# Slotted max units, key blocks in pairs, work moved from VectorE to GpSimd, and another tail in an attention block on 8 cores

## The chip, the cores and the metric

The kernel runs on all 8 NeuronCores of one Trainium2 chip, in two dies of four cores. Every core runs the same program on its own data, and no core waits for another. The metric is the time of the slowest core in microseconds of the device. Engines are named as in the profile: PE (TensorE) with its weight loads PEld, DVE (VectorE), ACT (ScalarE), POOL (GpSimd) and SP (SyncE, whose queue issues the DMAs).

## The reference

```python
x = x + attention(layernorm(x), Wq, bq, Wk, bk, Wv, bv, Wo, bo)   # 32 heads of 16, causal, softmax
x = x + experts(layernorm(x), router_w, router_b, A, Bm)
# attention: x is (2, 1024, 512)
scores = einsum('bhqd,bhkd->bhqk', q, k) / sqrt(16); masked above the diagonal; softmax; @ v; @ Wo.T + bo
# experts: 8 of rank 16, the two of the highest probability for each token
probs = softmax(flat @ router_w.T + router_b); topv, topi = top_k(probs, 2); gates = topv / sum(topv)
h = einsum('nd,erd->ner', flat, A); out = einsum('ner,eor->no', h * w[:, :, None], Bm) * 0.5
```

## The kernel before, in words

Four cores share one batch element of 1024 tokens. A core owns 256 query tokens, 32 of each block of 128, and computes K and V of all 1024. The 32 heads lie in four tiles of eight. Q and K are cut into three bf16 parts each, and the products of parts that matter are stacked along the contraction: 96 rows for the bare scores, then 8 mask rows and 2 rows that carry minus the row maximum of the query, so that a score product comes out ready for the exponential.

*Start.* SP loads x in eight tiles of 128 tokens and the weights. For each tile DVE takes the moments (L689, L691), POOL the inverse deviation (`inverse_deviation`, L488, L490), and either DVE (tiles 0 to 3) or ACT (tiles 4 to 7, which need a shift from DVE, `shift`, L696) normalises it. PE transposes it (L924), ACT copies the high part (`xT_high`, L542) and DVE takes the rest (`xT_low`, L702). Weights are cut the same way, with the low part on POOL (`weight_low`, L497, `wv_low`, L502).

*Projections* (`project`, L1018 to L1025): 20 units in the order of `PROJ`, each of 12 passes. For every unit of Q or K ("cut") ACT writes part 1 and 2, DVE the rest and part 3 (`rest_1`, L803, `part_3`, L810), and SP moves the parts into the stacks (`move_parts`). DVE and POOL work through written orders: `CUT_AFTER` names the weight pieces that are cut after a unit.

*Max units.* The row maximum needs the bare scores of all keys first. A "max unit" is one head, 128 queries and 512 keys: one product of 512 columns into a bank of a ring of three (L963), and one DVE instruction that takes the maximum, with the causal strip added on the diagonal (L757) or without (L760). There are 24 for each tile. When a tile's units are done, DVE cuts the maxima in two bf16 parts (`max_parts`), PE transposes them (L968, the item "max rows"), DVE copies them (L795), and SP writes them as two rows into the stack of Q (`load_max_rows`, L362).

*Rounds.* Round t handles tile t in two groups of four heads. A step is one group and one key block of 128: `scores_T` (L1050, four products, in the queries from the diagonal on), the exponential on ACT (L651), the mask of the diagonal on POOL (L526), and `pv` (L1065): four products, each for one head into its own 32 output partitions. Key block kb leaves 256 - 32 kb queries. PV lags three steps behind and is done for two steps together on odd steps. The last round goes by 128 queries. `ring_schedule` spreads the other ring items over the steps: the max units of tiles 1 to 3 (20 of tile 1 lie in the projections), the transposes of finished outputs ("out", L974) and of normalised attention ("att", L981). An item waits for its ring bank, and PE runs in its written order, so a late item holds all behind it.

*Last round and tail.* Wo (L1073) in four products of 512 columns for each 128 rows, residual and second layer norm (`second_norm`, L849), transposes of x2 (L1091), means of the down weights in four products (`means_of_down`, L1083), `centre_down`, the experts' down product with the router's eight columns (L1100), the router on DVE (`router`, L868 to L885), a transpose of the gated activations (L1106), the copy on ACT (L667), the up products (L1111), and the final addition (`finish`, L893). Rows 0 to 127 ride in the last round, rows 128 to 255 make the tail.

## Time and profile before

| | us |
|---|---|
| times of three runs | 163.26, 163.25, 162.69 |
| median | 163.25 |
| profiled execution, its own time | 163.25 |
| its span on the slowest core (core 7) | 161.2 |
| spans of the eight cores | 160.1 to 161.2 |
| PE busy | 143.5 |
| DVE busy | 111.0 |
| ACT busy | 78.5 |
| POOL busy | 46.1 |

The span runs from the first to the last instruction of a core; the execution's own time has 2.05 us more around it. Busy time is the sum of an engine's instructions without overlap. PE's instructions are pipelined and their ends modelled, so a busy PE is not PE at its peak: what counts is how far one group of matmuls moves the start of the next. Both dies have a median span of 160.7 us.

### The profile page before, as it was taken

How to read it: one execution, taken by the hardware profiler on the slowest of the kernel's cores; microseconds unless marked ns; L12 is line 12 of the kernel's file. 1: busy time of each engine (PE TensorE's matmuls, PEld its weight loads, DVE VectorE, ACT ScalarE, POOL GpSimd, SP SyncE). 2: the span in 40 equal slices, each digit the busy share in tenths (PEclk: the TensorE clock that was granted, in tenths of full speed). 3: DMA queues.
4: the chain of work that ended last, by engine and by line, in shares of the span. 5: the costliest groups of instructions: out<-in, count | busy, mean ns of one | idle time of the engine just before them, and what ended most of it. 6: DMA issues, size and time to landing. Idle time of an engine off the chain costs nothing.

```text
span 161.2 us, 3546 instructions; the slowest of 8 cores (160.1 to 161.2 us)
## 1 busy us (share of the span) xinstructions
PE 143.5 (89%) x1328; PEld 98.0 (61%) x1328; DVE 111.0 (69%) x295; ACT 78.5 (49%) x152; POOL 46.1 (29%) x110
## 2 busy tenths in 40 slices
PE   0379999999999999997999999999996999997833
PEld 0369868887567766663566656466654866674521
DVE  3898776663998969878999897979894221225452
ACT  3136887843104334123577485848673366573210
POOL 4475936720003301100042323222225220231100
PEclk9999999999999999999999999999999599999975
DMA  4799866547983444264654696000000000000003
GB/s 136 209 311 294 269 179 176 150 131 212 247 215 85 96 120 67 47 188 124 161 67 52 159 212 240 1 6 0 4 0 6 2 4 0 0 4 0 0 8 123
DMA packets 15892, 17.35 MB, mean 108 GB/s; under 512 B 2620, under 2 KB 12348, under 8 KB 15620
## 3 DMA queue, kind: packets, MB, share of 16 engines
q1 hardware_dynamic: 15876, 17.14, 40.2%
q8 instruction: 10, 0.16, 0.4%
q14 instruction: 6, 0.05, 0.1%
HBM read 7.93 MB, written 0.52 MB: 52 GB/s over the span
## 4 chain that ended last, share of the span: by engine, by line
PE 74%; DVE 9%; ACT 6%; DMA 5%; issue 2%; POOL 1%; SPq 1%; DVEq 0%; ACTq 0%
PE banks L963 13%; PE banks L1018 12%; PE banks L1065 12%; PE banks L1050 9%; PE banks L1022 9%; PE banks L1073 5%; DMA ks<-in_x 4%; PE banks L1025 4%; DVE junk L757 2%; PE banks L974 2%; PE banks L1111 2%; DVE mx L760 2%; ACT xh L537 1%; PE banks L924 1%; PE banks L1100 1%
## 5 line engine op out<-in xcount | busy, mean ns | idle before, releaser
L651 ACT ACTIVATE pt<-banks 128x512 f32<-128x512 f32 (+3 forms) x72 | 40.3, 601 | 22.5 <-PE banks L1050 22.4
L757 DVE CUSTOM_DVE_ANT_0 junk<-banks,strip 128x512 bf16<-128x512 f32 x64 | 42.6, 685 | 5.9 <-PE banks L963 5.8
L963 PE MATMUL banks<-ks,qs 96*128 96x512 bf16 x96 | 36.3, 387 | 1.3 <-DVE mx L760 0.8
L526 POOL TENSOR_SCALAR_AFFINE_SELECT pt<-pt 32x128 f32<-32x128 f32 x64 | 19.9, 316 | 58.5 <-ACT pt L651 57.8
L1050 PE MATMUL banks<-qs,ks 106*128 106x128 bf16 (+7 forms) x288 | 27.2, 220 | 0.9 <-DMA qs<-mt 0.7
L1050 PEld LDWEIGHTS banks<-qs,ks 106*128 106x128 bf16 x288 | 20.7, 99 | 10.8 <-issue 3.7
L1065 PE MATMUL banks<-pt,vg 128*32 128x128 f32 (+7 forms) x576 | 23.9, 283 | 1.1 <-POOL pt L526 1.1
L760 DVE TENSOR_REDUCE mx<-banks 128x1 f32<-128x512 f32 x32 | 22.0, 687 | 0.5 <-PE banks L963 0.2
L497 POOL TENSOR_TENSOR w_lo<-ks,w_hi 128x512 fp32r<-128x512 f32 x8 | 10.3, 1286 | 29.8 <-ACT w_hi L551 29.8
L963 PEld LDWEIGHTS banks<-ks,qs 96*128 96x128 bf16 x96 | 9.3, 97 | 15.6 <-DVE mx L757 5.3
L1065 PEld LDWEIGHTS banks<-pt,vg 128*32 128x32 f32 x576 | 13.3, 111 | 7.6 <-issue 2.3
L577 ACT ACTIVATE vg<-banks 128x512 f32<-128x512 f32 x8 | 4.8, 599 | 20.3 <-PE banks L1018 20.3
L924 PE MATMUL banks<-ident,xh 128*128 128x128 f32 x32 | 6.8, 358 | 6.5 <-DVE xh L713 6.5
L803 DVE SCALAR_TENSOR_TENSOR rest<-banks,bias_qk,split 128x512 f32<-128x512 f32 (+1 forms) x12 | 7.9, 658 | 6.7 <-ACT split L567 6.7
L1022 PE MATMUL banks<-xT_hi,w_hi 128*128 128x512 f32 (+1 forms) x36 | 10.9, 425 | 1.5 <-ACT xT_hi L542 1.5
L567 ACT ACTIVATE split<-banks,bias_qk 128x512 bf16<-128x512 f32 (+1 forms) x12 | 7.3, 612 | 8.8 <-PE banks L1022 5.9
L1018 PE MATMUL banks<-wv_hi,xT_lo 128*128 128x512 f32 x32 | 11.2, 457 | 0.0
L1018 PE MATMUL banks<-wv_lo,xT_hi 128*128 128x512 f32 x32 | 11.1, 461 | 0.0
L1018 PE MATMUL banks<-wv_hi,xT_hi 128*128 128x512 f32 x32 | 10.8, 453 | 0.0
L1022 PE MATMUL banks<-xT_lo,w_hi 128*128 128x512 f32 (+1 forms) x36 | 10.2, 402 | 0.0
L1022 PE MATMUL banks<-xT_hi,w_lo 128*128 128x512 f32 (+1 forms) x36 | 9.9, 393 | 0.0
L810 DVE TENSOR_TENSOR split<-rest,split 128x512 bf16<-128x512 f32 (+1 forms) x12 | 7.9, 654 | 2.8 <-ACT split L573 2.6
(95 smaller groups left out, 188.3 us busy)
## 6 DMA issues: line engine op xcount, KB each, us to landing
ks<-split SPq DMA_DIRECT2D x48, 128.0 KB, 2.4
ks<-in_x SPq DMA_DIRECT2D x8, 256.0 KB, 6.5
qs<-split SPq DMA_DIRECT2D x24, 64.0 KB, 2.0
ks<-in_wk SPq DMA_DIRECT2D x4, 256.0 KB, 6.8
ks<-in_wq SPq DMA_DIRECT2D x4, 256.0 KB, 5.7
ks<-in_wv SPq DMA_DIRECT2D x1, 1024.0 KB, 9.9
wo_sb<-in_wo SPq DMA_DIRECT2D x1, 1024.0 KB, 9.3
xq_sb<-in_xq SPq DMA_DIRECT2D x2, 256.0 KB, 4.0
```

What stands on the lines that cost most here:

```text
L497: pool.tensor_tensor(out=w_lo[:, at, :], in0=w_stage[:, at, :], in1=w_hi[:, at, :].bitcast(F32), op=ALU.subtract).then_inc(s_wlo, 1)
L526: pool.affine_select(out=blk, in_=blk, compare_op=ALU.is_ge, fill=0.0, base=0, pattern=[[0, HG], [1, OWN]], channel_multiplier=-1).then_in ...
L651: act.activation(dst, src, ACT.Exp, scale=Q_SCALE).then_inc(s_exp, 1)
L757: dve.tensor_tensor_reduce(junk[:, AT[x] % RING, :], ring_bank(x), strip[:, :], 1.0, LOW, ALU.add, ALU.max, dst).then_inc(s_emptied, 1)
L760: dve.tensor_reduce(dst, ring_bank(x), AX.X, ALU.max).then_inc(s_emptied, 1)
L924: m = pe.transpose(banks[:, bank, k * P:(k + 1) * P], src[:, k * P:(k + 1) * P], ident[:, :])
L963: pe.matmul(bank, qs[0:TERMS, t, j, i * P:(i + 1) * P], ks(t)[0:TERMS, j, c * CH:(c + 1) * CH], start=True, stop=True).then_inc(s_filled, 1)
L1018: m = pe.matmul(bank, xT[:, k, t * P:(t + 1) * P], (wv_hi, wv_lo)[b][:, k, :], start=start, stop=stop)
L1022: m = pe.matmul(bank[:, c0:c1], w, xT[:, k, c * CH + c0:c * CH + c1], start=start, stop=stop)
L1050: m = pe.matmul(dst, ks(t)[0:ROWS, j, kb * P:(kb + 1) * P], qs[0:ROWS, t, j, q0:q1], start=True, stop=True)
L1065: m = pe.matmul(banks[a * SLOT:(a + 1) * SLOT, O_BANK, q0:q1], vg_flat[:, kb, c:c + SLOT], pt[:, p % PB, a, 0:q1 - q0], start=(p == FIRST_ ...
L1073: m = pe.matmul(banks[:, LATE_BANK + 2 * i, :], attT[:, k, i * P:(i + 1) * P], wo_sb[:, k, :], start=(k == 0), stop=(k == KC - 1))
```

## The change

- *Start:* tile 2 is normalised by ACT; the shifts are computed by POOL behind the inverse deviations; `weight_low(1)` stays after tile 5, `weight_low(2)` goes behind tile 7. PE transposes the identity 20 times before its first work and 10 times before the first product (`keep_warm`).
- *Cuts:* part 3 of all cuts but the first two is computed by POOL in the order of the units.
- *Steps:* in rounds 0 to 2 the key blocks go 0, 7, 1, 6, 2, 5, 3, 4, so that each pair has 288 queries, and ring items are placed on odd steps only.
- *Max units of tiles 2 and 3* ("slotted"): a unit is four heads, one block of 32 own queries, and the keys that it can see of one half: four products of 32 output partitions and 128 to 512 columns. DVE takes the maximum over that width. To bring the maxima to rows, DVE spreads them by a table of slots and PE multiplies by a folding matrix. Tile 3's maxima come in two halves, heads 0 to 3 and 4 to 7, each with its own row load; step 48 needs the first, step 52 the second.
- *Loads:* Wo is loaded during the projections, the mask rows of tiles 1 and 2 go ahead of the first max rows.
- *x plus bias* is added in four pieces at steps 36 to 42, not in one at step 48.
- *Means of the down weights:* DVE adds the four chunks in two instructions, and PE makes one product.
- *Experts:* the router's logits are a product of their own; the down product comes out transposed (`experts_down_T`), the gate is spread and transposed alone, and DVE multiplies both into the operand of the up product; inverse sum and deviation are applied in the final addition.
- *Wo of rows 128 to 255* by halves of 256 columns in two banks: three first halves in the last round (steps 60, 64, 71), the rest in the tail, with three and three identity transposes by the second gate's transpose.

```diff
-ACT_NORMS = (4, 5, 6, 7)
+ACT_NORMS = (2, 4, 5, 6, 7)
...
+FIRST_ON_POOL = 2
+
+
+LOW_AFTER = (2, 5)
...
+SLOTTED = (2, 3)
+BLOCK_UNITS = [(gg, a, c) for gg in range(2) for a in range(TT) for c in range(a // 4 + 1)]
+HALVED = NT - 1
+HALF = NU // 2
+LAST_UNITS = TT + 4
+ROWSETS = [(t, None) for t in range(HALVED)] + [(HALVED, 0), (HALVED, 1)]
+
+SLOT_TABLES_STEP = 3
+
+
+def block_unit(v):
+
+    gg, a, c = BLOCK_UNITS[v]
+    w = OWN * SHARES * (a % 4 + 1) if c == a // 4 else CH
+    return gg, a, c, w, gg * TT + a
+
...
+EVEN_PAIRS = [kb for a in range(TT // 2) for kb in (a, TT - 1 - a)]
+STEPS = [(g, kb, kb * OWN, NQ) for g in range(FULL) for kb in EVEN_PAIRS]
...
-WO_EARLY = (LAST_ROUND + 12, LAST_ROUND + 20)
-CENTRE_STEP, WO_LAST_STEP, X2T_STEP, DOWN_STEP = LAST_ROUND + 2, LAST_ROUND + 15, LAST_ROUND + 18, LAST_ROUND + 21
+WO_EARLY = (LAST_ROUND + 12, LAST_ROUND + 16, LAST_ROUND + 23)
+XB_STEPS = tuple(ROUND_STEP[2] + 2 * n for n in range(2, 6))
+CENTRE_STEP, WO_LAST_STEP, X2T_STEP, DOWN_STEP = LAST_ROUND + 2, LAST_ROUND + 15, LAST_ROUND + 18, LAST_ROUND + 20
...
+            items.insert(HALF - EARLY[t + 1] + 2, ("max rows", t + 1))
             steps = steps[:LAST_UNITS]
-            after_step[steps[-1] + 3].append(("max rows", t + 1))
+            after_step[steps[-1] + 4].append(("max rows", t + 2))
...
+            if p % 2 == 0:
+                continue
...
+WARM = 3
+H_BANKS, GATE_BANKS = (LATE_BANK, RING_BANKS[0]), (RING_BANKS[2], RING_BANKS[1])
...
+            sp.wait_ge(s_xT, TT)
+            sp.dma_start(wo_sb[:, :, :], wo).then_inc(s_wo, 16)
...
+            mask_rows(1, 3)
...
+            def shift(i):
+
+                pool.wait_ge(s_rstd, inverted(i))
+                pool.tensor_scalar(ln_shift[:, i:i + 1], ln_mv[:, i:i + 1, 0], ln_rstd[:, i:i + 1], -1.0, ALU.mult, ALU.mult).then_inc(s_ln, 1)
+
+            for i in range(TT):
                 inverse_deviation(i, i + 1)
-            weight_low(0)
-            inverse_deviation(3, 4)
-            inverse_deviation(4, 5)
-            inverse_deviation(5, 6)
...
+            def part_3(u):
+                n, w = CUTS.index(u), CH if PROJ[u][0] == "k" else NQ
+                pool.wait_ge(s_q2, n + 1)
+                pool.tensor_tensor(out=split[:, n % SB, 2, 0:w], in0=rest[:, n % 2, 0:w], in1=split[:, n % SB, 1, 0:w],
+                                   op=ALU.subtract).then_inc(s_q3_pool, 1)
+
+            for u in range(FIRST_ON_POOL, NPROJ):
+                for what, n in CUT_AFTER.get(u, ()):
                     (weight_low if what == "w" else wv_low)(n)
+                if PROJ[u][0] != "v":
+                    part_3(u)
+            pool.wait_ge(s_pos, POS)
+            pool.tensor_scalar(block_strip[:, :], kpos_row[:, :], qpos_col[:, 1:2], NEG, ALU.is_gt, ALU.mult).then_inc(s_bstrip, 1)
             for p in range(NS):
                 if DIAG[p]:
...
+                if t in SLOTTED:
+                    _, a, c, w, col = block_unit(v)
+                    if c == a // 4 and t == SLOTTED[0]:
+                        dve.wait_ge(s_bstrip, 1)
+                    filled(x)
+                    dst, scores = mx[:, t, c, col:col + 1], ring_bank(x)[:, 0:w]
+                    if c == a // 4:
+                        dve.tensor_tensor_reduce(junk[:, AT[x] % RING, 0:w], scores, block_strip[:, CH - w:CH], 1.0, LOW, ALU.add,
+                                                 ALU.max, dst).then_inc(s_emptied, 1)
+                    else:
+                        dve.tensor_reduce(dst, scores, AX.X, ALU.max).then_inc(s_emptied, 1)
+                    return
...
+            def slotted_parts(r):
+
+                t, h = ROWSETS[r]
+                whole = h is None
+                gg0, gg1 = (0, HT // HG) if whole else (h, h + 1)
+                c0, c1, e0, e1 = gg0 * TT, gg1 * TT, gg0 * HG * TT, gg1 * HG * TT
+                n, at = e1 - e0, (0 if whole else MROWS * e0)
+                dve.wait_ge(s_emptied, EMPTIED["max unit", t, NU // 2 - 1 if h == 0 else NU - 1])
+                dve.tensor_tensor(out=mf[:, c0:c1], in0=mx[:, t, 0, c0:c1], in1=mx[:, t, 1, c0:c1], op=ALU.max).then_inc(s_mf, 1)
+                dve.wait_ge(s_mf, r + 1)
+                dve.wait_ge(s_slots, 2)
+                shape = [P, gg1 - gg0, HG, TT]
+                dve.tensor_tensor(out=mfx[:, e0:e1].rearrange("p (g b a) -> p g b a", b=HG, a=TT),
+                                  in0=mf[:, c0:c1].rearrange("p (g a) -> p g a", a=TT).unsqueeze(2).to_broadcast(shape),
+                                  in1=slots[:, :].unsqueeze(1).unsqueeze(3).to_broadcast(shape), op=ALU.mult).then_inc(s_mfx, 1)
+                dve.wait_ge(s_mfx, sum(ROWSETS[q][0] in SLOTTED for q in range(r + 1)))
+                dve.tensor_copy(mbx[:, at:at + n], mfx[:, e0:e1]).then_inc(s_m1, 1)
+                dve.wait_ge(s_m1, r + 1)
+                dve.tensor_tensor(out=mbx[:, at + n:at + 2 * n], in0=mfx[:, e0:e1], in1=mbx[:, at:at + n],
+                                  op=ALU.subtract).then_inc(s_mb, 1)
...
-                if PROJ[u][0] != "v":
-                    part_3(u)
+
+            def add_chunks_of_down():
+                dve.wait_ge(s_late, LATE)
+                dve.tensor_tensor(out=down_sum[:, 0:2, :], in0=down_sb[:, 0:2, :], in1=down_sb[:, 2:4, :], op=ALU.add).then_inc(s_dsum, 1)
+                dve.wait_ge(s_dsum, 1)
...
+                    dve.wait_ge(s_wo_done, 1 if i == 0 else 2 + h)
+                    bank = SPARE_BANK if i and h else LATE_BANK + 2 * i
...
+                spread = [P, E, R]
+                dve.tensor_tensor(out=gate[:, i, :].rearrange("p (e r) -> p e r", e=E), in0=expd.unsqueeze(2).to_broadcast(spread),
+                                  in1=rest.unsqueeze(2).to_broadcast(spread), op=ALU.subtract).then_inc(s_gate, 1)
                 after(7)
-                dve.tensor_tensor(out=chosen, in0=expd, in1=rest, op=ALU.subtract).then_inc(s_rt, 1)
-                after(9)
-                dve.scalar_tensor_tensor(out=hw[:, i, :].rearrange("p (e r) -> p e r", e=E),
-                                         in0=hs[:, i, :].rearrange("p (e r) -> p e r", e=E), scalar=inverse,
-                                         in1=chosen.unsqueeze(2).to_broadcast([P, E, R]), op0=ALU.mult,
-                                         op1=ALU.mult).then_inc(s_hw, 1)
+                dve.tensor_scalar(rs[:, 3, i:i + 1], inverse, deviation, -LORA_SCALE, ALU.mult, ALU.mult).then_inc(s_rt, 1)
+
+            def gated(i):
...
+                if p in XB_STEPS:
+                    n = XB_STEPS.index(p)
+                    i, c = n // 2, slice(n % 2 * 2 * P, (n % 2 + 1) * 2 * P)
                     dve.wait_ge(s_xq, 16 * (QT + 1))
-                    dve.tensor_tensor(out=xq_sb[:, :, :], in0=xq_sb[:, :, :],
...
             second_norm(1)
+            gated(0)
             router(1)
-            for n in range(len(UPS)):
+            gated(1)
+            finish(0)
...
+            def keep_warm(n, bank=PROJ_BANK + PROJ_BANKS - 1):
+                for _ in range(n):
+                    pe.transpose(banks[:, bank, 0:P], ident[:, :], ident[:, :])
+
+            keep_warm(20)
...
+                    if t in SLOTTED:
+                        gg, a, c, w, _ = block_unit(v)
+                        for b in range(HG):
+                            j = gg * HG + b
+                            m = pe.matmul(bank[b * SLOT:(b + 1) * SLOT, 0:w], qs[0:TERMS, t, j, a * OWN:(a + 1) * OWN],
+                                          ks(t)[0:TERMS, j, c * CH:c * CH + w], start=True, stop=True)
+                        m.then_inc(s_filled, 1)
...
+                    if t in SLOTTED:
+                        n = MROWS * HT * TT
+                        c0, c1 = (0, n) if h is None else (h * n // 2, (h + 1) * n // 2)
+                        pe.matmul(bank[0:c1 - c0, 0:OWN], mbx[:, c0:c1], fold[:, :], start=True, stop=True).then_inc(s_filled, 1)
+                    else:
...
+                    if (u, q) == (0, 0):
+                        keep_warm(10)
...
+                if p == LAST_ROUND + TPC:
+                    pe.wait_ge(s_mrow, 16 * MROWS * len(ROWSETS))
...
+                pe.matmul(banks[:, LATE_BANK + 2, 0:ER + E], mean_w[:, :], down_sum[:, 2, :], start=True, stop=True).then_inc(s_wmean, 1)
...
+            pe.wait_ge(s_exp, NS)
+            project_out(1, 0, 1)
             fill(TAIL[0])
-            project_out(1, 2)
+            project_out(1, 1, 1)
             fill(TAIL[1])
-            project_out(1, KC - 1)
-            transpose_gated(0)
+            project_out(1, 2, 1)
+            project_out(1, KC - 1, 0)
+            project_out(1, KC - 1, 1)
+            transpose_gate(0)
+            experts_down_T(0, 0, 2)
             transpose_x2(1)
+            experts_down_T(0, 2, KC)
+            router_logits(1)
+            experts_down_T(1, 0, KC)
             experts_up(0)
-            experts_down(1)
-            transpose_gated(1)
+            keep_warm(WARM, O_BANK)
+            transpose_gate(1)
+            keep_warm(3, O_BANK)
             for n in range(1, len(UPS)):
                 experts_up(n)
 
...
```

## Rows read from the trace of the kernel before

**Rows 1.** The page: busy time of the engines, and the chain by engine.

```profile
PE 143.5 (89%) x1328; PEld 98.0 (61%) x1328; DVE 111.0 (69%) x295; ACT 78.5 (49%) x152; POOL 46.1 (29%) x110
...
PE 74%; DVE 9%; ACT 6%; DMA 5%; issue 2%; POOL 1%; SPq 1%; DVEq 0%; ACTq 0%
```

**Rows 2.** Timeline of the start: start us, us, engine, line, operands, [idle before <-releaser].

```profile
10.60 1.11 PE L924 MATMUL banks<-ident,xh 128*128 128x128 f32 x4
...
13.21 1.20 PE L1022 MATMUL banks<-xT_hi,w_lo 128*128 128x256 f32 x4
...
16.38 0.64 PE L1022 MATMUL banks<-xT_hi,w_lo 128*128 128x256 f32 x4
...
17.59 1.24 DVE L696 SCALAR_TENSOR_TENSOR ln_shift<-ln_mv,ln_rstd 128x1 f32<-128x1 f32 x1 [1.00 <-POOL ln_rstd L490]
...
24.47 1.16 PE L1022 MATMUL banks<-xT_hi,w_hi 128*128 128x512 f32 x4 [0.62 <-ACT xT_hi L542]
```

**Rows 3.** Groups by line and form, whole span: busy us, mean ns | idle before.

```profile
L810 DVE TENSOR_TENSOR split<-rest,split 128x512 bf16<-128x512 f32 x8 | 5.9, 740 | 2.3 <-ACT split L573 2.1
...
L810 DVE TENSOR_TENSOR split<-rest,split 128x256 bf16<-128x256 f32 x4 | 1.9, 483 | 0.5 <-ACT split L573 0.5
...
L497 POOL TENSOR_TENSOR w_lo<-ks,w_hi 128x512 fp32r<-128x512 f32 x8 | 10.3, 1286 | 29.8 <-ACT w_hi L551 29.8
...
L502 POOL TENSOR_TENSOR wv_lo<-ks,wv_hi 128x512 fp32r<-128x512 f32 x4 | 5.7, 1449 | 4.5 <-ACT wv_hi L556 4.5
```

**Rows 4.** Timeline at the end of the projections, TensorE.

```profile
76.06 0.39 PE L963 MATMUL banks<-ks,qs 96*128 96x512 bf16 x1 [0.77 <-DVE mx L760]
```

**Rows 5.** Groups by line and form from 80 to 122 us.

```profile
L757 DVE CUSTOM_DVE_ANT_0 junk<-banks,strip 128x512 bf16<-128x512 f32 x35 | 23.1, 685 | 2.6 <-PE banks L963 2.6
...
L963 PE MATMUL banks<-ks,qs 96*128 96x512 bf16 x50 | 18.3, 384 | 0.5 <-DVE mx L757 0.4
```

**Rows 6.** Timeline in rounds 0 and 1; a merged row names its first form only.

```profile
86.67 0.39 PE L963 MATMUL banks<-ks,qs 96*128 96x512 bf16 x1
...
87.23 0.60 PE L963 MATMUL banks<-ks,qs 96*128 96x512 bf16 x2
...
93.77 0.27 PEld L1065 LDWEIGHTS banks<-pt,vg 128*32 128x32 f32 x16 [0.30 <-issue]
...
93.77 0.38 PE L1065 MATMUL banks<-pt,vg 128*32 128x64 f32 x16
...
95.55 1.02 PE L1065 MATMUL banks<-pt,vg 128*32 128x256 f32 x16
```

**Rows 7.** Timeline of the change-over and the last round, TensorE.

```profile
121.38 0.22 PE L968 MATMUL banks<-ident_b,mb 128*32 128x128 bf16 x1
...
123.23 0.37 PE L1065 MATMUL banks<-pt,vg 128*32 128x96 f32 x8 [0.88 <-POOL pt L526]
...
124.26 0.57 PE L1050 MATMUL banks<-qs,ks 106*128 106x128 bf16 x8 [0.66 <-DMA qs<-mt]
...
125.56 2.16 PE L1083 MATMUL banks<-down_sb,mean_w 128*128 128x136 f32 x8
...
128.76 0.56 PE L1050 MATMUL banks<-qs,ks 106*128 106x128 bf16 x8
...
133.78 1.08 PE L1073 MATMUL banks<-wo_sb,attT 128*128 128x512 f32 x2
```

**Rows 8.** Busy time by stretch: PE, PEld, DVE, ACT, POOL, then granted clock.

```profile
126.00:127.00 1.00, 1.00 (x6) 1.00 (x6) 0.00 (x0) 0.23 (x1) 0.34 (x2) 0.50 0.03 8
...
157.00:158.00 1.00, 1.00 (x4) 0.69 (x3) 0.22 (x1) 0.00 (x0) 0.00 (x0) 0.50 0.70 262
```

**Rows 9.** Timeline of the tail.

```profile
149.31 1.13 PE L1073 MATMUL banks<-wo_sb,attT 128*128 128x512 f32 x2 [0.46 <-ACT attT L633]
...
153.61 0.23 DVE L868 SCALAR_TENSOR_TENSOR rt<-banks,ln_rstd,minus_rb 128x8 f32<-128x8 f32 x1 [1.43 <-PE banks L1100]
...
156.52 2.07 PE L1111 MATMUL banks<-lb_sb,hwT 128*128 128x256 f32 x4 [0.37 <-ACT hwT L667]
```

More of the change, by code:

```diff
@@ L815, in _ @@
             xT_low(5)
-            shift(7)
             part_3(0)
@@ L854, in router @@
             def router(i):
-                logits, expd, top, rest, chosen = (rt[:, n, i, :] for n in range(5))
+                logits, expd, top, rest = (rt[:, n, i, :] for n in range(4))
                 least, total, inverse = (rs[:, n, i:i + 1] for n in range(3))
-                late = banks[:, LATE_BANK + 2 * i, :]
                 deviation = ln_rstd[:, TT + i:TT + i + 1]
```

208 lines of the change are left out of this document (128 added, 80 removed).

## The prediction, made before the changed kernel was seen to run

> **What bounds the kernel now.** I read the page first: engine totals and the chain of waits [rows 1]. TensorE is busy 89% of the span and holds 74% of the chain. DVE is busy 69% but holds only 9%, so a DVE saving counts only where TensorE is seen to wait for it. Next the timeline, stage by stage, for the places where TensorE does not run at its own pace, and last the granted clock of those places. Four stages come out.
>
> *Start, 0 to 24.5 us.* TensorE waits for normalised x. Its matmuls also run at half pace: four 256-column ones take 1.20 us at 13.2 us and 0.64 us at 16.4 us [rows 2]. On the path is one exchange between engines: DVE waits 1.00 us for POOL's inverse deviation before it can write tile 6's shift [rows 2], and ACT's normalise waits for that shift. The third-tile product that needs all of x starts at 24.47 us and waits for ACT's last xT_hi.
>
> *Projections, 24.5 to 78 us.* TensorE is full, except at the end, where it waits 0.77 us in one piece for DVE to empty a ring bank [rows 4].
>
> *Rounds 0 to 2, 78 to 122 us.* TensorE is the bound: of 42 us its max-unit matmuls lost 0.5 us to waits in all, and the DVE instructions behind them waited 2.6 us for TensorE [rows 5].
>
> *Change-over to the last round, 121.4 to 128.8 us.* Waits of 0.88 us (POOL) and 0.66 us (the DMA of the max rows), eight matmuls of the means in 2.16 us, and a granted clock of 0.50 at 126 us [rows 7, 8]. The 0.50 is the 1.2 GHz level. The tail from 149.3 us on is a latency chain, again at 0.50 from 155 us [rows 8, 9].
>
> **The change, part by part.**
>
> (a) *Start.* The four shifts leave DVE, so its statistics of tiles 5 to 7 no longer stand behind them, and tile 2's normalise goes to ACT. Followed instruction by instruction from the times of the trace, ACT's normalise of tile 6 moves from 18.9 to about 17.6 us, that of tile 7 from 21.0 to 19.6, and the all-x product from 24.47 to about 23.2. The last part runs through ACT, which carries 0.8 us more than before. I take -1.2. The ends: +1.0 (the 30 warm-up transposes, 0.28 us each cold by four in 1.11 us [rows 2]; the first 20 take some 5 us of a wait that ends near 6.5 us, and the next 10 can hold the first product), and -2.9 (all five cold groups of four at 0.64 instead of 1.20 us, with nothing late behind).
>
> (b) *Part 3 of ten cuts from DVE to POOL.* DVE loses 6 x 0.74 + 4 x 0.48 = 6.4 us [rows 3]. On POOL each costs about 1.29 us, like the subtraction of the same size, in all some 12 us; POOL waits 29.8 us before its weight subtractions, so it has the room [rows 3]. TensorE is the bound in most of that stage. What comes back is the 0.77 us wait and some of the DVE queue that goes on into step 0. I take -0.9, ends +2.5 (the part-3 moves into the stacks come too late for the first max unit) and -1.5.
>
> (c) *Max units of tiles 2 and 3 in slots.* 48 units, each now four matmuls of 32 columns of the array, over 384 positions in the mean instead of 512 (per half tile 2 x (128+256+384+512) + 4 x 512 = 4608 over 12 units). On the full array one 512-column unit takes 0.39 us alone and two take 0.60 us, so a further one costs about 0.21 us, 0.42 ns a column [rows 6]. Whether four narrow matmuls overlap is not shown for bf16. The nearest row is PV, four heads in four 32-column strips: two steps of 256 and 224 positions take 1.02 us, two of 64 and 32 take 0.38 [rows 6], so 1.67 ns a position for all four heads. A full-width f32 product of 512 columns takes 1.08 us [rows 7], about 1.7 ns a column once its drain is off. So four f32 strips with different moving data cost what one matmul costs. For bf16 the same gives 384 x 0.42 = 0.16 us a unit, 48 x 0.053 = -2.6 us. With no overlap a unit is 0.64 us and the sum is +20.5 us. I take -2.6, since PV is the same form, and keep the other end as a rival.
> What hides the switch of tile form: after a wide matmul the first narrow weight load waits 0.30 us for "issue" [rows 6], and the 96-position group's 0.38 us is mostly not columns. Each pair of steps already pays this once for PV. The new schedule puts all ring items on odd steps, around the two PVs, so the slotted units ride in the same excursion. The Trainium skill (TensorEngine Tiling (Array Packing), Key Properties) says that a change of tiling mode drains the engine; the trace agrees with its 0.30 us. By that rule alone, with each unit outside an excursion, 48 x 0.30 would be +14 us; the order of the change avoids it.
> DVE gets 48 x 128 positions less at about 1 ns each (0.74 against 0.48 us for 256 more [rows 3]), 6.2 us, all off the path and more than the slotted parts' extra small operations and the four x-plus-bias pieces. The even key pairs change no column count; I give them nothing.
>
> (d) *Change-over.* From the old transpose of max rows (121.38) to step 52's scores (128.76) pass 7.4 us [rows 7]. In the new order heads 0 to 3 of tile 3 have their rows made eight steps earlier (after step 37, not 45), so step 48 does not wait. The x-plus-bias addition no longer lies beside POOL's mask work. The means are one product instead of four: 2.16 us for eight records at the low clock become about 0.3 us at the high one. DVE's two additions for it lie in idle DVE time. What is left after the second rows' matmul: scores of 320 positions x 4 (0.53), two PV groups of 288 and 224 positions at 1.67 ns plus 0.22 each (1.3), means 0.3, out transposes 0.4, so 2.5 us. The second rows themselves take copy and DMA, about 2.9 us (old: 121.38 to 124.26 [rows 7]), and step 52 waits for them: so about 3.3 us instead of 7.4, -4.1. I take -3.7; ends -1.0 (the wait only moves to step 52, clock low again) and -4.5.
>
> (e) *Last round.* Wo of rows 128 on: three half products instead of two whole ones, half of a 1.08 us product moved into the tail's waits, -0.45; router logits instead of 136 columns: the weight loads stay, -0.15. Together -0.6, ends 0 and -1.
>
> (f) *Tail.* The last Wo product by halves in two banks lets DVE begin 256 columns earlier, 256 x 1.7 ns = -0.4 [rows 9]. The gate chain loses one small DVE operation and a wide one gets cheaper, -0.2. The product of the experts-down waits nowhere, since it goes beside the router's DVE work, which with the copy behind it fills 153.61 to 156.52 [rows 9]. If the clock stays at 2.4 GHz, the last up products take half of 2.07 us [rows 9], and the transpose before them 0.2 less: -1.2. Against it, the transpose of the second gate now queues behind down products, one 512-column up product and three warm-up transposes, about 2.3 us of TensorE against 1.9 of DVE: +0.3. Sum -1.5; ends +0.5 and -2.2.
>
> **Sum.** -1.2 -0.9 -2.6 -3.7 -0.6 -1.5 = -10.5. The profiled execution took 163.25 us, its span 161.2 plus 2.05 around it, and equals the median of the three runs (163.25). So 152.75, say 152.8 us.
>
> **Rivals.**
> 1. *Slower: narrow bf16 matmuls do not overlap.* Place: the 48 slotted units; price +20.5 instead of -2.6. Then 163.25 - 7.9 + 20.5 = 175.9 us. It decides from a unit cost of 0.21 + 7.9/48 = 0.38 us on. For it: no bf16 row of this form. Against: PV's 1.67 ns a position. 4%.
> 2. *The warm-up does not hold the clock.* All fillers are transposes. The trace shows transposes and products together at the low pace at 10.6 and 13.2 us and products at the full one at 16.4 [rows 2]; that transposes alone raise it or hold it, no row shows. Then (a) keeps its order gain of 0.6, and the 1.1 us of the tail is gone: 154.5 us. The Trainium skill (TensorE: Matmul & The Clock Gate, Part 4: PE-mode transpose) says transposes do not count as activity for the clock; no row here separates this. 12%.
> 3. *The latency only moves.* The second rows' DMA at step 52, or POOL's part 3 ahead of the first units, costs what (b) and (d) gave in part: 2 to 4 us less gain, 155 to 157 us. For it: the same copy and DMA take 2.9 us on the path before [rows 7]. Against: eleven steps of lead for the first half, and POOL's 29.8 us of waits. 14%.
> 4. *It does not do what it says.* The units ride with PV but each burst waits for a ring bank: three banks, up to three units and an out in a burst. At about 0.55 us of DVE a unit (0.685 [rows 5] less 0.13) against a pair of steps of some 1.7 us this is just enough; if not, the -2.6 becomes about 0: 155.4 us. 8%.
>
> My forecast 62%, its own range 151 to 154.5. A measurement of this kernel cannot tell less than 0.5% (0.8 us) from no change. All cases but the first end faster: faster 0.95, same 0.01, slower 0.04. The range for 8 in 10 takes in rivals 2 and 4, most of 3, and the larger gains of (a) and (d): 150.3 to 157.0.
>
> **What would show it.** (a) The all-x product starts near 23 us, and the 256-column matmuls before 13 us take 0.64 us for four. (b) No TensorE wait for DVE around 76 us; POOL busy up by 12 us. (c) A slotted unit moves the next matmul on by about 0.16 us, and steps 0 to 47 take some 3 us less. (d) From the second rows' matmul to step 52's scores 3.3 us, clock 1.00 there. (f) Clock 1.00 at the last up products. The prediction is wrong if slotted units take more than 0.3 us, or if the first max units wait for the stacks.

## The result, and the profile after

The changed kernel takes 154.77 us (median of four runs, 154.44 to 154.91) against 163.25 (162.69 to 163.97) for the kernel before: a ratio of 0.9475, 95% interval 0.9435 to 0.9515. The forecast was 152.8 in a range from 150.3 to 157.0. On the chip of e9 to e12 cores 4 to 7 were always at a lower clock, so those four runs are compared by the median span of cores 0 to 3.

The page of the changed kernel (core 0, the slowest): span, busy time of the engines, granted clock in 40 slices, chain by engine. It answers to [rows 1].

```profile
span 153.2 us, 3999 instructions; the slowest of 8 cores (152.4 to 153.2 us)
PE 142.3 (93%) x1527; PEld 102.5 (67%) x1527; DVE 102.7 (67%) x294; ACT 79.5 (52%) x153; POOL 57.4 (37%) x126
...
PEclk9999999999999999999999999999999999999999
...
PE 67%; DVE 16%; ACT 5%; DMA 4%; POOL 3%; issue 2%; SPq 1%; DVEq 0%; ACTq 0%
```

DVE lost 8.3 us of work and POOL gained 11.3, yet DVE's share of the chain rose from 9% to 16%: DVE stands on the path in the start and around the first steps. PE's busy time fell by only 1.2 us while the span fell by 8.0, but the new figure holds 36 filler transposes, laid into waits (busy us, mean ns | idle before):

```profile
L1054 PE MATMUL banks<-ident 128*128 128x128 f32 x36 | 6.7, 357 | 2.0 <-POOL ident_b L531 2.0
```

All else that PE does takes 7.9 us less. The 8.0 us by stages, each boundary being the start of a TensorE instruction. The first three columns hold the slowest core of each kernel (before: core 7; after: core 0), the fourth the difference of the means over all eight cores:

| stage, up to | before | after | difference | mean of 8 cores | forecast |
|---|---|---|---|---|---|
| (a) all-x product | 24.47 | 24.02 | -0.45 | -1.14 | -1.2 |
| (b) first scores | 78.16 | 77.23 | -0.48 | -0.46 | -0.9 |
| (c) last max-rows product | 121.38 | 120.87 | +0.42 | +0.42 | -2.6 |
| (d) scores of step 52 | 128.76 | 123.68 | -4.57 | -4.39 | -3.7 |
| (e) last pv | 146.63 | 140.66 | -0.89 | -0.96 | -0.6 |
| (f) end of the span | 161.2 | 153.2 | -2.03 | -1.54 | -1.5 |

The differences are those of the stages' lengths (for (c), 43.22 before and 43.64 after). Stage (a) shows why one core is not enough. The all-x product starts between 23.77 and 25.05 us on the cores of the kernel before (mean 24.52) and between 23.13 and 24.02 on those of the changed kernel (mean 23.38); core 0, the slowest, happens to be its latest, and core 7 lies at the mean of the kernel before. The rounds, in contrast, take the same time on all cores within 0.02 us.

Step (c) looks lost altogether, but 0.83 us of that is the boundary. The timeline of TensorE in the change-over of the changed kernel (start us, us, engine, line, operation, operands, tile, form, count, [idle before <-releaser]), to be held against [rows 7]:

```profile
120.25 0.70 PE L1219 MATMUL banks<-pt,vg 128*32 128x192 f32 x16
120.87 0.20 PE L1116 MATMUL banks<-fold,mbx 128*64 128x32 bf16 x1
121.01 0.61 PE L1204 MATMUL banks<-qs,ks 106*128 106x128 bf16 x8
...
122.35 0.48 PE L1239 MATMUL banks<-down_sum,mean_w 128*128 128x136 f32 x2
...
123.68 0.56 PE L1204 MATMUL banks<-qs,ks 106*128 106x128 bf16 x8
```

Behind the last rows product the 128-query scores of step 48 come at once; there is no wait, and the means are two records in 0.48 us. In the kernel before, the next rows behind it are other work, and the scores of step 48 come nearly three microseconds later:

```profile
121.53 0.46 PE L1050 MATMUL banks<-qs,ks 106*128 106x64 bf16 x8
121.93 0.43 PE L1065 MATMUL banks<-pt,vg 128*32 128x128 f32 x8
```

Those eight score products (steps 46 and 47) and the PV of steps 44 and 45 now stand *ahead* of the rows product, since it comes two steps later, behind step 47 and not 45: the last unit lies one step later (`LAST_UNITS`), and the product is placed one further behind it (`steps[-1] + 4`, not `+ 3`). In the run with the old key order (e5) the same scores and PV stand ahead of it too, from 121.59 to 122.42, and take 0.83 us. So 0.8 us of plain work left stage (d) and entered stage (c). (c) and (d) together, which the boundary between them does not touch, went from 50.60 to 46.45 us: -4.15, in the mean of the cores -3.97, against a forecast of -6.3. What the experiments had to settle is where the missing 2.2 us are.

The start, timeline of DVE and then of POOL in the changed kernel:

```profile
19.61 0.69 DVE L768 TENSOR_TENSOR xT_lo<-banks,xT_hi 128x512 fp32r<-128x512 f32 x1 [0.32 <-ACT xT_hi L613]
20.22 1.85 DVE L924 TENSOR_TENSOR split<-rest,split 128x512 bf16<-128x512 f32 x1
21.99 0.74 DVE L917 SCALAR_TENSOR_TENSOR rest<-banks,bias_qk,split 128x512 f32<-128x512 f32 x1
...
23.43 0.69 DVE L924 TENSOR_TENSOR split<-rest,split 128x512 bf16<-128x512 f32 x1
```

```profile
18.96 2.56 POOL L554 TENSOR_TENSOR w_lo<-ks,w_hi 128x512 fp32r<-128x512 f32 x2
```

The same part 3 takes 1.85 us at 20.22, while POOL subtracts weights (18.96 to 21.52), and 0.69 at 23.43. xT_lo, which reads one operand from PSUM, is not slowed at 19.61. The chain of waits passes through that 1.85 us. The Trainium skill (Trainium Architecture — The Big Picture, What this means for kernel authors) says that DVE and GpSimd contend for a shared port pair and that it is "an exclusive lock (not a bandwidth split)"; the trace agrees: the part 3 with both inputs in SBUF ends only after POOL's instruction does, at 22.07. The forecast had read [rows 2] as a wait for the inverse deviation alone. But the shift there takes 1.24 us for one column, from 17.59 to 18.83 (0.15 us for the same instruction at 14.83), and POOL's timeline of the kernel before has a subtraction that ends at 18.82:

```profile
17.53 1.29 POOL L497 TENSOR_TENSOR w_lo<-ks,w_hi 128x512 fp32r<-128x512 f32 x1
```

Max units in slots, timeline of TensorE in the changed kernel:

```profile
90.21 0.40 PE L1102 MATMUL banks<-ks,qs 96*32 96x512 bf16 x4
90.44 0.67 PE L1219 MATMUL banks<-pt,vg 128*32 128x192 f32 x16
90.93 0.34 PE L1102 MATMUL banks<-ks,qs 96*32 96x128 bf16 x8
91.20 0.70 PE L1204 MATMUL banks<-qs,ks 106*128 106x256 bf16 x8
91.83 0.35 PE L1102 MATMUL banks<-ks,qs 96*32 96x384 bf16 x4
92.01 0.56 PE L1219 MATMUL banks<-pt,vg 128*32 128x160 f32 x12
```

The four narrow matmuls overlap: a unit of 512 columns moves the next group on by 0.23 us (90.21 to 90.44), one of 384 by 0.18, two units together (the merged row names its first form, 128) by 0.27. The rival of no overlap, with 0.64 us a unit, is out.

### The profile page after: what moved, and what is told of

It is laid out like the page before. It is cut to its first block, busy times and chain, and to the rows that moved or that the text cites. A ratio compares the mean times of both kernels' runs of the same rounds, so it can differ in the third digit from the quotient of the medians.

```text
span 153.2 us, 3999 instructions; the slowest of 8 cores (152.4 to 153.2 us)
## 1 busy us (share of the span) xinstructions
PE 142.3 (93%) x1527; PEld 102.5 (67%) x1527; DVE 102.7 (67%) x294; ACT 79.5 (52%) x153; POOL 57.4 (37%) x126
## 4 chain that ended last, share of the span: by engine, by line
PE 67%; DVE 16%; ACT 5%; DMA 4%; POOL 3%; issue 2%; SPq 1%; DVEq 0%; ACTq 0%
PE banks L1170 11%; PE banks L1204 10%; PE banks L1219 9%; PE banks L1174 9%; PE banks L1102 6%; PE banks L1230 5%; PE banks L1107 5%; DMA ks<-in_x 4%; DVE junk L831 4%; PE banks L1177 4%; PE banks L1124 2%; DVE mx L834 2%; DVE rest L917 1%; PE banks L1275 1%; ACT split L638 1%
## 5 line engine op out<-in xcount | busy, mean ns | idle before, releaser
L723 ACT ACTIVATE pt<-banks 128x512 f32<-128x512 f32 (+5 forms) x72 | 39.9, 596 | 16.5 <-PE banks L1204 16.2
L1204 PE MATMUL banks<-qs,ks 106*128 106x128 bf16 (+7 forms) x288 | 24.1, 220 | 0.9 <-ACT pt L723 0.3
L831 DVE CUSTOM_DVE_ANT_0 junk<-banks,strip 128x512 bf16<-128x512 f32 x32 | 21.6, 688 | 4.3 <-PE banks L1107 4.2
L1219 PE MATMUL banks<-pt,vg 128*32 128x128 f32 (+7 forms) x576 | 22.7, 276 | 0.0
L1219 PEld LDWEIGHTS banks<-pt,vg 128*32 128x32 f32 x576 | 15.0, 109 | 5.9 <-POOL pt L596 0.7
L1107 PE MATMUL banks<-ks,qs 96*128 96x512 bf16 x48 | 18.6, 390 | 0.2
L822 DVE CUSTOM_DVE_ANT_0 junk<-banks,block_strip 128x128 bf16<-128x128 f32 (+3 forms) x32 | 15.3, 487 | 3.9 <-PE banks L1102 3.4
L581 POOL TENSOR_TENSOR split<-rest,split 128x512 bf16<-128x512 f32 (+1 forms) x10 | 9.8, 983 | 15.2 <-ACT split L644 15.2
L1102 PE MATMUL banks<-ks,qs 96*32 96x512 bf16 (+3 forms) x192 | 15.0, 331 | 0.0
L1107 PEld LDWEIGHTS banks<-ks,qs 96*128 96x128 bf16 x48 | 4.6, 96 | 11.5 <-DVE mx L831 4.7
```

Source lines behind the costliest of these rows:

```text
L723: act.activation(dst, src, ACT.Exp, scale=Q_SCALE).then_inc(s_exp, 1)
L822: dve.tensor_tensor_reduce(junk[:, AT[x] % RING, 0:w], scores, block_strip[:, CH - w:CH], 1.0, LOW, ALU.add, ALU.max, dst).then_inc(s_empt ...
L831: dve.tensor_tensor_reduce(junk[:, AT[x] % RING, :], ring_bank(x), strip[:, :], 1.0, LOW, ALU.add, ALU.max, dst).then_inc(s_emptied, 1)
L1102: m = pe.matmul(bank[b * SLOT:(b + 1) * SLOT, 0:w], qs[0:TERMS, t, j, a * OWN:(a + 1) * OWN], ks(t)[0:TERMS, j, c * CH:c * CH + w], start= ...
L1107: pe.matmul(bank, qs[0:TERMS, t, j, i * P:(i + 1) * P], ks(t)[0:TERMS, j, c * CH:(c + 1) * CH], start=True, stop=True).then_inc(s_filled, 1)
L1204: m = pe.matmul(dst, ks(t)[0:ROWS, j, kb * P:(kb + 1) * P], qs[0:ROWS, t, j, q0:q1], start=True, stop=True)
```

## Experiments

Each ratio is to the kernel before on the same chip; "rounds" is the time from the first scores to the last rows product (43.64 in the changed kernel), "change-over" from there to the scores of step 52 (2.81). The chips differ by up to two microseconds in the projections (53.2 us on all cores of the first, 54.3 to 55.2 on cores 0 to 3 of the one of e5 to e8), so times of different groups are compared by ratio and by stage. Theory A, at first: the new pair order makes the rounds wait for exponentials. Theory B: excursions to the narrow tile form cost more than their columns. Theory C: the columns saved are worth what was forecast, and something else eats them.

**e1, whole units again.**

```diff
-SLOTTED = (2, 3)
+SLOTTED = ()
-HALVED = NT - 1
+HALVED = -1
```

> The change with the max units of tiles 2 and 3 as before it (one 512-column product over 128 queries each, 24 a tile) and tile 3's rows in one load; all else of the change stays. Stage measured: from the first scores to the last max-rows product, 43.6 us in the changed kernel. Theory C (columns bound TensorE there, as predicted): +2.6 us in that stage. Theory A (slots save the columns, but the stage is now set by the exponential of the step two back and by waits for DVE's maxima): 0 to +1 us in that stage. Theory B (narrow products cost more than their columns): the stage gets shorter, by 1 to 4 us. In all three the change-over to step 52 gets longer by 1 to 3 us, since the whole row load then stands before step 48.

Ratio 0.983 (0.980 to 0.986), 161.02 us. Rounds 44.46, change-over 6.83 on core 0 and 7.26 on the slowest: slots and halves together are worth 4.8 us on core 0 and 5.3 on the slowest, 4.0 and 4.5 of it in the change-over. The change-over differs from core to core here, from 5.5 to 7.26 us, mean 6.48, while the rounds do not.

**e2, key blocks in the natural order.**

```diff
-EVEN_PAIRS = [kb for a in range(TT // 2) for kb in (a, TT - 1 - a)]
+EVEN_PAIRS = list(range(TT))
```

> The change with the key blocks of rounds 0 to 2 in their natural order 0 to 7; items still on odd steps only, slots stay. Theory A (the pair order puts a wide exponential, 0.7 to 1.0 us, on the way from one pair's scores to the next pair's four times in eight steps): the stage of 43.6 us gets shorter by 1 to 2 us, time 153 to 154. Theory C (column counts alone): no change, 154.8 within 0.5. Third possibility: the natural order puts two wide exponentials in one pair and the ring items ride unevenly: +1 to +2 us, so that the pair order was a gain.

0.950 (0.947 to 0.953). Rounds 43.60: unchanged, so theory A is out. The change-over grew to 3.3 (a wait of 0.4 us for the DMA at step 52).

**e3, ring items on all steps.**

```diff
-            if p % 2 == 0:
-                continue
```

> The change with ring items on every step, not on odd ones only; pair order and slots stay. About 24 slotted units then stand between two groups of wide products, away from PV. If each such excursion costs the switch of tile form (0.30 us of idle weight loads on entry, in the trace of before): +5 to +7 us. If the switch is free there: 0. If spreading the items frees DVE and the exponential loop more than the switch costs: faster.

0.962 (0.960 to 0.964). Rounds 46.38, 2.7 us more. The group of the slotted units' weight loads (busy us, mean ns | idle before <-releasers), first of the changed kernel, then of e3:

```profile
L1102 PEld LDWEIGHTS banks<-ks,qs 96*32 96x32 bf16 x192 | 4.6, 95 | 1.3
```

```profile
L1100 PEld LDWEIGHTS banks<-ks,qs 96*32 96x32 bf16 x192 | 4.2, 94 | 4.0 <-issue 2.2 <-DVE mx L820 0.4 <-DVE mx L823 0.2
```

The idle time ahead of them rose by just the 2.7 us, most of it "issue". In e3's order 30 of the 48 slotted units lie on 20 even steps, without a PV. That is 0.14 us for each such step, at most 0.11 of it "issue", not the 0.30 of [rows 6]. The Trainium skill (TensorEngine Tiling (Array Packing), Key Properties) says that changing the tiling mode drains the engine; the trace agrees in kind, at this smaller price, and placing the units beside PV is worth 2.7 us.

**e4, all slotted units 512 wide.**

```diff
-    w = OWN * SHARES * (a % 4 + 1) if c == a // 4 else CH
+    w = CH
```

> The change with every slotted unit over 512 key positions, so the maxima of some rows run over keys that the mask excludes (only the subtracted maximum changes). 16 units a tile grow by 192 positions in the mean, in all 48 x 128. Theory C: +2.6 us (TensorE bound). Theory A: +0 to +1 us, as TensorE has slack behind the exponentials, and DVE's 6 us more lie there too. If DVE is close to bound: +3 or more.

0.970 (0.963 to 0.976). Rounds 46.33 to 46.48 us on six cores, 2.7 more (46.99 and 49.77 on cores 3 and 5, where TensorE waited 0.6 and 1.9 us for a load of max rows). So the narrow widths are worth 2.7 us, and something else takes the gain. But the edit makes the maxima on DVE wider too: TensorE's listed waits in the rounds of core 0 are 2.5 us against 1.5 in the changed kernel, the 1.0 more all for DVE. The columns on TensorE alone are thus worth some 1.7 us, an estimate; theory C holds in kind.

**e5, the old rounds** (e1 and e2 and e3 in one; the rows product stays behind step 47).

> The change with rounds 0 to 2 as before it: natural key order, ring items on every step, wide max units, tile 3's rows whole. The stage from the first scores to the last max-rows product was 43.2 us before, 43.6 in the changed kernel, 44.45 with wide units in the new schedule. If the schedule on odd steps costs wide units something: the stage comes back to 43.2, time 159.5 to 160.5. If the extra cost lies in what DVE now does there (slot tables, x plus bias): 44 to 44.5, time near 161.

0.980 (0.977 to 0.984). Rounds 44.28, change-over 6.61 on the slowest core (5.8 to 6.65). With the 0.83 us of work that changed sides, the kernel before has 44.05 in the same sense, and e1, in the new schedule, 44.46: the new schedule costs wide units 0.2 us at most. Only this run showed the boundary error.

**e6, slots kept, tile 3's rows in one set.**

```diff
-HALVED = NT - 1
+HALVED = -1
```

> The change with tile 3's max rows in one set after step 47, slots and pair order kept. The changed kernel takes 2.8 us from the last rows product to step 52's scores, before it was 7.4, with wide units and one load 7.3. Theory: nearly all of that is the row load, which with one set stands before step 48: 2.8 becomes 5 to 7 us; against it the stage before loses the wait for the first half's maxima, -0.5 to -1. Time 157 to 159. Rival: the means, the x-plus-bias addition and the clock made most of it: at most +1.5 us.

0.967 (0.964 to 0.971). Rounds 42.48, change-over 6.76 on core 0. TensorE on the slowest core, and the stretches behind it (PE, PEld, DVE, ACT, POOL, granted clock, DMA share, GB/s):

```profile
121.20 0.19 PE L1115 MATMUL banks<-fold,mbx 128*128 128x32 bf16 x1
123.96 0.57 PE L1203 MATMUL banks<-qs,ks 106*128 106x128 bf16 x8 [2.57 <-DMA qs<-ms]
...
125.28 0.80 PE L1238 MATMUL banks<-down_sum,mean_w 128*128 128x136 f32 x2
```

```profile
126.00:127.00 1.00, 1.00 (x21) 0.68 (x19) 0.80 (x2) 0.28 (x1) 0.60 (x2) 0.50 0.03 8
127.00:128.00 1.00, 1.00 (x11) 0.92 (x8) 0.21 (x2) 0.00 (x0) 0.00 (x0) 0.50 0.00 0
```

One set of rows leaves the copy and the DMA on the path, 2.57 us idle, and the clock falls to 0.50 behind it, as in [rows 7, 8]. Halving removes both, -3.95 us in the change-over (-3.9 in the mean of the cores), and costs +1.16 in the rounds. The single set stands worse here than in the kernel before: there 0.83 us of other work lay behind its product, and the waits were 0.88 and 0.66 us. No run puts the single set's product back behind step 45, so the net gain of 2.8 us holds against this placing, and less is likely against the old one. Against e1, slots alone are worth 44.46 - 42.48 = 2.0 us.

**e7, the first half's rows three places later.**

```diff
-            items.insert(HALF - EARLY[t + 1] + 2, ("max rows", t + 1))
+            items.insert(HALF - EARLY[t + 1] + 5, ("max rows", t + 1))
```

> The change with the product of the first half of tile 3's max rows three items later in the ring, so that DVE has finished the maxima when TensorE comes to it. In the trace TensorE waits 0.55 us there, and the pair of steps takes about 1 us more than the others. Theory (the waits for rows eat part of the slots' gain): -0.5 to -1.0 us, 153.8 to 154.3. Rival (the wait is given back at the next ring item or by the exponentials): no change.

0.946 (0.942 to 0.949). Rounds 43.57, 0.1 less: the 0.5 to 1.0 us of the theory did not come. The wait went where the second row below shows, to a unit behind it (first the changed kernel, then e7):

```profile
111.04 0.18 PE L1116 MATMUL banks<-fold,mbx 128*64 128x32 bf16 x1 [0.55 <-DVE mx L822]
```

```profile
111.03 0.35 PE L1102 MATMUL banks<-ks,qs 96*32 96x384 bf16 x4 [0.46 <-DVE mx L822]
```

DVE is the bound for that moment, whichever instruction of TensorE meets it.

**e8, no filler transposes at all** (the four calls of `keep_warm` out).

> The change without any filler transposes, at the start (30) and in the tail (6). Rival 2 of the prediction (transposes do not raise or hold the clock): no change, 154.8. The prediction's main line: at the start the matmuls are at half pace until about 15 us again and the all-x product is 0.3 to 1.5 us later; in the tail the up products run at 1.00 only if the down products alone hold the clock: +0 to +1.1. In all +0.3 to +2.5 us, 155 to 157.3.

0.954 (0.951 to 0.958). The start, first the changed kernel, then e8:

```profile
6.29 1.41 PE L1060 MATMUL banks<-ident,xh 128*128 128x128 f32 x8
...
10.21 0.71 PE L1174 MATMUL banks<-xT_hi,w_hi 128*128 128x256 f32 x4 [1.42 <-ACT xT_hi L613]
```

```profile
6.43 2.02 PE L1059 MATMUL banks<-ident,xh 128*128 128x128 f32 x8 [6.43 <-DVE xh L779]
...
9.38 1.20 PE L1171 MATMUL banks<-xT_hi,w_hi 128*128 128x256 f32 x4 [0.94 <-ACT xT_hi L613]
...
12.62 0.71 PE L1171 MATMUL banks<-xT_hi,w_lo 128*128 128x256 f32 x4
```

Transposes alone do bring the full pace: after 20 of them and nothing else, eight transposes take 1.41 us and not 2.02, and the first product 0.71 and not 1.20. The Trainium skill (TensorE: Matmul & The Clock Gate, Part 4: PE-mode transpose) says that a transpose doesn't count as activity for the clock; these rows do not agree with it. (The granted-clock column shows 1.00 here in both kernels, so at the start only the durations tell the level.) But it buys nothing: e8's all-x product starts at 22.99 to 23.57 us on the eight cores, those of e5 to e7, with the fillers and on the same chip, at 22.83 to 24.06. In both, TensorE waits there for ACT's last xT_hi. In the tail the fillers do nothing at all: the clock stays at 1.00 without them, and from last pv to the last up products pass 8.58 us against 8.63. Its 0.7% is a wait of 0.78 to 1.10 us for the row DMA at step 52, on all cores. On cores 0 and 4 the two loads land 2.5 to 3.0 us after their issue; in the changed kernel, and in e7 on e8's chip, it is 1.6 to 1.7. Why they are slower in e8 no run shows; it shows how thin the cover there is.

For e9 to e12 the figure is the median span of cores 0 to 3: 160.7 us for the kernel before, as on the first chip. The changed kernel did not run on this chip; its 152.6 is that of its own runs, so differences of a few tenths rest on the stages.

**e9, three moves** (part 3 of the first cut on DVE behind the second cut's rest and xT_low(6); slot tables in the projections; e7's edit).

```diff
-            part_3(0)
             rest_1(1)
             xT_low(6)
+            part_3(0)
...
                 if u == 6:
                     causal_masks()
+                    slot_tables()
```

> The changed kernel with three moves: on DVE rest_1 of the second cut and xT_low(6) stand ahead of part 3 of the first cut; the slot tables are computed after the causal masks in the projections instead of at step 3; the first half rows of tile 3 come three places later. Theory S (part 3 of the first cut, 1.85 us on DVE while POOL subtracts weights, stands in the chain that ends in the all-x product): without it ahead the chain loses about that 1.85 us less the two operations that now come first, so the all-x product comes 0.5 to 0.7 us earlier than in the changed kernel (24.02), and everything behind it too. Theory T (the two slot tables, 0.65 us on DVE, are in the chain at the first steps where DVE is the bound): the stage from the first scores to the last rows product falls by up to 0.6 us. Both: ratio to the changed kernel 0.992 to 0.995, so some 0.940 to 0.943 of the kernel before. Rival: the part 3 only changes places with another operation beside POOL, and the tables are hidden in the projections or not at all: within 0.2 us of the changed kernel.

152.05 us, 0.946 of before. DVE and TensorE on core 0:

```profile
20.77 0.75 DVE L919 SCALAR_TENSOR_TENSOR rest<-banks,bias_qk,split 128x512 f32<-128x512 f32 x1 [1.11 <-ACT split L638]
...
22.04 1.28 DVE L926 TENSOR_TENSOR split<-rest,split 128x512 bf16<-128x512 f32 x2
```

```profile
22.82 1.16 PE L1175 MATMUL banks<-xT_hi,w_hi 128*128 128x512 f32 x4
```

Part 3, now behind POOL's subtractions, takes 0.64 us each. From the first 512-column product to the all-x product pass 7.15 us on cores 0 to 4, in the changed kernel 7.72: theory S holds, 0.57. But the projections behind it grew from 53.2 to 53.5, so 0.3 is given back. Rounds were 43.36 on six cores, 43.85 and 43.73 on cores 2 and 3; e7, whose edit is in here, had 43.57 alone, so the slot tables are worth 0.2, not theory T's 0.6. The whole is 0.5 us (0.4%) better than the changed kernel, and e12 stands 0.2 behind it.

**e10, the means in four products** (the chunks' additions out).

```diff
-                pe.matmul(banks[:, LATE_BANK + 2, 0:ER + E], mean_w[:, :], down_sum[:, 2, :], start=True, stop=True)
+                for k in range(KC):
+                    m = pe.matmul(banks[:, LATE_BANK + 2, 0:ER + E], mean_w[:, :], down_sb[:, k, :], start=(k == 0), stop=(k == KC - 1))
```

> The changed kernel with the means of the down weights in four products on TensorE again and without DVE's two additions; nothing else. Theory M (TensorE is the bound there at full clock): three more products of 136 columns in f32 a core and their weight loads, 0.24 us each by the 0.48 us for two in the changed kernel's trace, so +0.7 us from the last rows product to step 52's scores. Rival M0 (the half rows' DMA for step 52 covers it; the changed kernel has little or no wait there, but other runs had 0.4 to 0.8 us): the same time within 0.2 us, the products lying in what would be a wait. Rival M1 (the clock falls there again as before): +1.5 us or more.

Timeline of TensorE in the change-over:

```profile
122.13 1.17 PE L1238 MATMUL banks<-down_sb,mean_w 128*128 128x136 f32 x8
```

153.35 us, 0.7 more; change-over 3.42 on all four cores, +0.61. Theory M holds: eight records in 1.17 us, where [rows 7] has 2.16 for them at the low clock. The new means of the down weights are worth 0.6 to 0.7 us.

**e11, part 3 on DVE again.**

```diff
-FIRST_ON_POOL = 2
+FIRST_ON_POOL = 12
```

(with `part_3(u)` in DVE's loop behind its ring items, and out of POOL's).

> The changed kernel with part 3 of all cuts on DVE again, behind the ring items of its unit as in the kernel before; nothing else. By the prediction's step (b) the time from the all-x product to the first scores grows by 0.9 us, with a wait of TensorE for DVE again near 76 us, and POOL is busy 12 us less. Rival P0 (the projections are bound by TensorE, and DVE's operations get slower anyway while POOL subtracts, so what DVE saves it loses): within 0.3 us. Rival P1 (DVE is the bound at the end of the projections and into the first steps, since the schedule puts more max units ahead): +2 us or more.

153.0 us, 0.4 more. All-x product to first scores 53.75, +0.53; the wait of [rows 4] is back with its 0.77 us (timeline of TensorE):

```profile
75.49 0.39 PE L1106 MATMUL banks<-ks,qs 96*128 96x512 bf16 x1 [0.77 <-DVE mx L832]
```

So step (b) was right in kind, and its size is that one wait less a little. POOL is busy 8.9 us less.

**e12, DVE's extras out of the rounds** (x plus bias at step 56, slot tables in the projections).

> The changed kernel with DVE's new operations taken out of rounds 0 to 2: the four x-plus-bias pieces (0.41 us each) all at step 56, and the slot tables (0.65 us) after the causal masks in the projections. Theory D (these extras cost the 1.1 us that the rounds with wide units and the old order lost against the kernel before): from the first scores to the last rows product 1.0 to 1.1 us less than in the changed kernel on the same chip; in the last round at most +0.3 us from the additions. Rival D0 (DVE has slack there, and the loss is in TensorE's waits for exponentials): within 0.3 us in that stage.

152.2 us, 0.4 less. Rounds 43.07 to 43.48 on the four cores, and step 52 to last pv 16.98 as before. Theory D gets 0.2 to 0.6 us where it wanted 1.0 to 1.1; by then that figure itself had fallen, since 0.83 of it was the boundary.

## Why the prediction came out as it did, step by step

The total was 2 us too good, and inside the range. In the means over the cores, (a) and (f) came as forecast, (b) gave half, (e) more, and all of the shortfall lies in the rounds.

(a) *The size right in the mean (-1.14 for -1.2), with a price overlooked.* The all-x product came near 23.2 on five cores of eight, as said; on the slowest it came at 24.02. The warm pace came too (256-column products at 0.71 before 13 us, not 0.64), but e8, without fillers, starts the product at 23.29 in the mean, so it has no part in the gain: the order of the work gives it all, not the 0.6 that rival 2 left to it. What I overlooked is the part 3 that now meets POOL's two weight subtractions and takes 1.85 us, not 0.69: I followed DVE's queue with the durations of the old trace. e9 moves it and gets 0.57 back in this stage.

(b) *Half, -0.46 for -0.9.* The wait near 76 us is gone and POOL is 11.3 us busier, both as said. e11 gives 0.53 for the edit. The rest of the DVE queue that I counted on was not on the path.

(c) *The mechanism right, the size 0.6 too large, and costs beside it put at nothing.* Slots alone give -2.0 (e1 to e6) for -2.6. The price of a slotted unit, 0.16 us, measured 0.23, 0.18 and 0.135 (half of 0.27) in the rows above; over 24, 8 and 16 units that is 0.19 us in the mean. With the 0.21 that I took for a wide unit the gain would be only 1.0 us. That price was low too: in e1 a wide unit moves the scores behind it on by 0.23 us and a PV behind it by 0.30.

```profile
113.79 0.39 PE L1106 MATMUL banks<-ks,qs 96*128 96x512 bf16 x1
114.02 0.69 PE L1203 MATMUL banks<-qs,ks 106*128 106x256 bf16 x8
114.56 0.38 PE L1106 MATMUL banks<-ks,qs 96*128 96x512 bf16 x1
114.86 0.70 PE L1218 MATMUL banks<-pt,vg 128*32 128x160 f32 x16
```

So two errors of one sign left the difference nearly right: that is luck. The statement that steps 0 to 47 take 3 us less was wrong: their stage took 0.4 more, or 0.4 less once the 0.83 us that changed sides are counted on both sides.

(d) *The step that failed.* Its own sentence (3.3 us from the second rows to step 52, clock 1.00) came true, even 2.81. But I subtracted 3.3 from the 7.4 of [rows 7] as if both held the same work: 0.83 us of scores and PV only changed sides. Without them the stage gave 3.74 us (3.56 in the mean) for the -3.7 taken, since 2.81 was better than 3.3: the sum came out by luck. And I charged the two sets of rows nothing in the rounds, where e6 shows them at 1.16 us: DVE's maxima must be done before the first half's product, and TensorE waits 0.55 us for them. The low clock was part of the old price: in the kernel before, core 2 kept 1.00 all through and took 6.09 us, the other seven 7.21 to 7.56 (core 7 at 0.50 from 125 to 128 us). The accounts of (c) and (d) together, in the means over the cores:

| | rounds | change-over | sum |
|---|---|---|---|
| before | 43.23 | 7.20 | 50.43 |
| new schedule and other edits, wide units, one set of rows (e1) | 44.46 | 6.48 | 50.94 |
| slots, one set (e6) | 42.48 | 6.71 | 49.19 |
| the changed kernel | 43.65 | 2.81 | 46.46 |

So +0.5, -1.8, -2.7. The missing 2.2 us of the rounds are thus +1.16 for the second set of rows, 0.6 less from the slots, and 0.4 between 44.06 (43.23 and the 0.83) and e1's 44.46. That last is at least in part DVE's new operations there, which I had put off the path: e12 gives 0.2 to 0.6 for them. Why two sets of rows cost 1.16 is shown only in half: moving the first one (e7) moved the wait and left the time.

(e) *-0.96 for -0.6*, with no experiment of its own. The clock has no part in it: core 2 of the kernel before, at 1.00 into this stage, took 17.88 us, and the changed kernel takes 16.98 on every core.

(f) *-1.54 for -1.5, in the mean.* The up products take 1.13 us for four, not 2.07 [rows 9], at clock 1.00, as said. Filler transposes have no part in it (e8); the down products, which now lie beside the router's work on DVE, are PE work where there was an idle stretch, and what kept the clock is argued from that, not tested alone.

*Rivals.* The first, narrow matmuls that don't overlap, is out. The second said that transposes neither raise nor hold the clock: that they raise it is shown, that they are needed is refuted. The third, latency that only moves, came nearest in kind: the time is 154.8, and 1.16 us of the change-over's gain is paid back ahead of it. The fourth, units that wait for ring banks, left 0.5 us waits and no more; slots kept 2.0 of 2.6.

## What to carry to other kernels

Compare the stages of two kernels in all cores, not only in the slowest of each: where the slowest lies late at the start, a stage looks short that was not. Before subtracting two intervals, list the instructions inside both: a boundary that is itself moved carries work across. When work goes to POOL, look through DVE's queue for operations whose inputs all lie in SBUF and that will now lie beside it, and put operations that read PSUM there instead. And where a group of products waits for a copy and a DMA, splitting the group so that the first part comes steps earlier pays even at the price of a second copy, because the idle time also costs the clock behind it.

## What was not expected of the hardware

A DVE instruction with two SBUF inputs took 1.85 us instead of 0.69 when POOL ran two subtractions beside it. A small cast (128 x 16, its one input in SBUF) in the projections is caught too (timeline of DVE, changed kernel):

```profile
61.19 1.08 DVE L845 CAST mb<-mf 128x16 bf16<-128x16 f32 x1
```

POOL's part 3 runs there from 61.08 to 62.24, and the cast ends at 62.27. Transposes alone raised TensorE to its full pace: what came behind the first twenty ran at it. And an excursion to the 32-column form costs about 0.14 us when it stands alone, less than the 0.30 us of idle weight loads that one row suggested.
